# A spectral mask from one VectorE reduction with absolute values, in place of ScalarE's absolute value and VectorE's maximum

### What is the reference?

```python
def _block(x, ...):                      # L = 4 of them, THR = 0.01
    xn = _ln(transpose(x, (0, 2, 3, 1)), ln1w, ln1b)
    xf = rfft2(xn, axes=(1, 2), norm='ortho')
    o1r, o1i = relu(complex product of xf with w1, plus b1)
    o2r, o2i = complex product of (o1r, o1i) with w2, plus b2
    mask = ((abs(o2r) > THR) | (abs(o2i) > THR)).astype(o2r.dtype)
    o2r = o2r * mask
    o2i = o2i * mask
    xs = irfft2(complex(o2r, o2i), s=(H, W), axes=(1, 2), norm='ortho')
    x = residual + transpose(xs, (0, 3, 1, 2))
    h = gelu(_ln(x, ln2w, ln2b) @ mw1 + mb1, approximate=False)
    return x + h @ mw2 + mb2
```

### Which lines change?

ScalarE no longer writes absolute values. VectorE reduces o2 over its real and imaginary part with the larger absolute value, and writes that into the mask buffer, which is now a ring of three in the same memory. VectorE then compares as before.

```diff
+        def mask_of(j):
+            return mag[:, j % 3 // 2, :, j % 3 % 2]
...
                 def masked(n, j):                       # GpSimd
-                    before, mask = N_CHUNK * n, mag[:, j % 2, :, 0]
+                    before, mask = N_CHUNK * n, mask_of(j)
...
                 def masks(n, j):                        # VectorE
                     before = N_CHUNK * n
-                    k, top = chunk(j), mag[:, j % 2, :, 0]
-                    dve.wait_ge(s_mag, before + j + 1)
-                    V.tensor_tensor(top[:, 0:k], top[:, 0:k], mag[:, j % 2, 0:k, 1], ALU.max).then_inc(s_top, 1)
+                    k, top = chunk(j), mask_of(j)
+                    dve.wait_ge(s_o2, before + j + 1)
+                    if before + j >= 3:
+                        dve.wait_ge(s_masked, before + j - 2)
+                    V.tensor_reduce(top[:, 0:k], o2[:, j % 3, 0:k].rearrange("p k r c -> p k c r"), AX.X, ALU.max,
+                                    apply_absolute_value=True).then_inc(s_top, 1)
                     dve.wait_ge(s_top, 2 * (before + j) + 1)
                     V.tensor_scalar(top[:, 0:k], top[:, 0:k], THR, None, ALU.is_gt).then_inc(s_top, 1)
...
-                def magnitude(n, t):                    # ScalarE
-                    before, j = N_CHUNK * n, t - 2
-                    if 0 <= j < N_CHUNK:
-                        k = chunk(j)
-                        act.wait_ge(s_o2, before + j + 1)
-                        if j == 0 and n:
-                            act.wait_ge(s_sq_read, squares_before(SETS * (n - 1) - 1, 1, 1) + 1)
-                        if j >= 2:
-                            act.wait_ge(s_masked, before + j - 1)
-                        A(mag[:, j % 2, 0:k], o2[:, j % 3, 0:k], ACT.Abs).then_inc(s_mag, 1)
...
-                    parts(n, q, 0, other, other, magnitude, other)
```

More of the change, by code:

```diff
@@ L1087, in afno_layers @@
         s_fh, s_xf, s_mix1, s_o1, s_mix2, s_o2 = (sem(n) for n in ("fh", "xf", "mix1", "o1", "mix2", "o2"))
-        s_mag, s_top, s_masked, s_sym, s_ends = (sem(n) for n in ("mag", "top", "masked", "sym", "ends"))
+        s_top, s_masked, s_sym, s_ends = (sem(n) for n in ("top", "masked", "sym", "ends"))
         s_ih, s_iy = sem("ih"), [sem("iy_dve"), sem("iy_act")]
@@ L1519, in spectrum @@
                         A(xf[:, 0:cols], bank[0][:, 0:cols], ACT.Copy).then_inc(s_xf, 1)
-                def magnitude(n, t):
-                    before, j = N_CHUNK * n, t - 2
-                    if 0 <= j < N_CHUNK:
-                        k = chunk(j)
-                        act.wait_ge(s_o2, before + j + 1)
-                        if j == 0 and n:
-                            act.wait_ge(s_sq_read, squares_before(SETS * (n - 1) - 1, 1, 1) + 1)
-                        if j >= 2:
-                            act.wait_ge(s_masked, before + j - 1)
-                        A(mag[:, j % 2, 0:k], o2[:, j % 3, 0:k], ACT.Abs).then_inc(s_mag, 1)
-                def other(n, i):
-                    pass
                 def backward(n, i):
@@ L1606, in _ @@
                     parts(n, q, 1, inverse, forward, spectrum, backward)
-                    if q == BACKWARD_SLOT // 4 - 1:
-                        parts(n, q, 1, other, other, magnitude, other)
                     if mlp:
@@ L1618, in _ @@
                             square(*strip)
-                    if q != BACKWARD_SLOT // 4 - 1:
-                        parts(n, q, 1, other, other, magnitude, other)
                     parts(n, q, 2, inverse, forward, spectrum, backward)
@@ L1623, in _ @@
                         mlp_delta(Q - 1)
-                    parts(n, q, 2, other, other, magnitude, other)
                     parts(n, q, 3, inverse, forward, spectrum, backward)
-                    parts(n, q, 3, other, other, magnitude, other)
                     if q == 12:
```

### What did one profiled run look like?

One profiled execution on the slowest core, in us unless ns is written; L12 is line 12 of the kernel. 1 busy time (PEld: TensorE's weight loads), 2 busy tenths in 40 slices (PEclk: granted clock), 3 DMA queues, 4 the chain that ended last, 5 costly groups with the idle time before them and its releaser, 6 DMA issues. The chain is left out here.

```text
span 3583.9 us, 53035 instructions
## 1 busy us (share of the span) xinstructions
PE 3266.5 (91%) x18285; PEld 1967.2 (55%) x18285; DVE 2413.5 (67%) x4148; ACT 2339.5 (65%) x3749; POOL 1656.8 (46%) x1389
## 2 busy tenths in 40 slices
PE   6946699999999999998999999999999999979689
PEld 2735464646474646464646464646464646334257
DVE  4956676767676667666767677677767674536677
ACT  3955576767676767677767676766666666646468
POOL 4445545454646454545454545555454543210242
PEclk7968899999999999999999999999999999989889
DMA  9850001010101010313120101111111111356898
GB/s 327 271 183 24 30 30 64 32 65 30 65 30 65 30 65 30 118 48 141 48 89 30 65 30 65 36 65 41 54 42 53 42 53 42 141 188 189 263 300 239
DMA packets 250281, 334.10 MB, mean 93 GB/s; under 512 B 22304, under 2 KB 195616, under 8 KB 242608
## 3 DMA queue, kind: packets, MB, share of 16 engines
q1 hardware_dynamic: 241664, 315.29, 26.0%
q0 software_dynamic: 7904, 15.57, 1.6%
q10 hardware_dynamic: 464, 0.02, 0.0%
HBM read 188.06 MB, written 142.74 MB: 92 GB/s over the span
## 5 line engine op out<-in xcount | busy, mean ns | idle before, releaser
L1546 ACT ACTIVATE images<-a_wide,a_up_b 128x1024 f32<-128x1024 f32 x512 | 569.0, 1111 | 137.0 <-PE a_wide L1728 135.6
L1728 PE MATMUL a_wide<-images 64*128 64x512 f32 x2048 | 579.9, 641 | 37.0 <-ACT images L1546 36.3
L1308 POOL TENSOR_TENSOR images<-a_o,a_mag 128x256 f32<-128x256 f32 (+1 forms) x512 | 365.1, 738 | 389.3 <-DVE a_mag L1410 389.3
L1739 PE MATMUL a_result<-images 128*64 128x512 f32 x2048 | 495.9, 604 | 32.5 <-DVE images L1421 32.3
L1266 POOL TENSOR_TENSOR images<-images,a_stat 128x512 f32<-128x512 f32 x256 | 268.5, 1050 | 520.1 <-DVEq L1455 503.0
L1393 DVE TENSOR_TENSOR a_o<-a_bank,a_mix_b 128x512 f32<-128x512 f32 (+1 forms) x272 | 181.4, 667 | 257.3 <-PE a_bank L1685 253.5
L1703 PEld LDWEIGHTS a_bank<-a_dft_h,a_g 128*128 128x128 f32 x2080 | 272.4, 191 | 129.0 <-issue 129.0
L1685 PEld LDWEIGHTS a_bank<-a_mix,a_o 128*128 128x128 f32 x2080 | 253.6, 192 | 152.8 <-issue 131.3
L1685 PE MATMUL a_bank<-a_mix,a_o 128*128 128x128 f32 x2080 | 299.1, 286 | 8.2 <-DVE a_o L1393 4.2
L1739 PEld LDWEIGHTS a_result<-images 128*64 128x64 f32 x2048 | 128.0, 136 | 314.1 <-issue 291.1
L1440 DVE TENSOR_REDUCE a_stat<-a_sq 128x16 f32<-128x1024 f32 x240 | 290.6, 1211 | 9.3 <-ACT a_sq L1580 8.3
(11 more groups left out here) (204 smaller groups left out, 6235.2 us busy)
## 6 DMA issues: line engine op xcount, KB each, us to landing
rows<-images SPq DMA_DIRECT2D x112, 512.0 KB, 2.8
images<-rows SPq DMA_DIRECT2D x105, 512.0 KB, 4.3
box_xc<-in_x SPq DMA_DIRECT2D x16, 1024.0 KB, 16.2
box_x<-in_x SPq DMA_DIRECT2D x64, 256.0 KB, 4.3
turned<-box_o SPq DMA_DIRECT2D x64, 256.0 KB, 3.6
images<-turned SPq DMA_DIRECT2D x16, 1024.0 KB, 12.4
planes<-box_work SPq DMA_DIRECT2D x64, 256.0 KB, 3.6
box_xc<-planes SPq DMA_DIRECT2D x16, 1024.0 KB, 19.0
```

The lines of the kernel that those rows point to most:

```text
L1308: ins = G.tensor_tensor(y[n % 2][:, :, to].rearrange("p c k -> p k c"), o2[:, j % 3, lo:4, r], mask[:, lo:4], ALU.mult)
L1546: A(hidden[:, i % 2, j], wide[:], ACT.Gelu, bias=up_b2[:, l, j:j + 1]).then_inc(s_hid, 1)
L1728: mm = M(wide[:, half * BANK:(half + 1) * BANK], up_fold[cs, l, j * P:(j + 1) * P], yc[cs, i % 2], start=True, stop=True)
L1739: mm = M(result[half * C:(half + 1) * C, :], down[:, l, j, :], hidden[:, i % 2, j, half * BANK:(half + 1) * BANK], start=j == 0, stop=j == ...
```

### What were the times without the change?

| | |
|---|---|
| median of three runs | 3583.87 us |
| span of the profiled execution | 3583.9 us |
| TensorE matmuls busy | 3266.5 us (91%), 18285 instructions |
| VectorE busy | 2413.5 us (67%), 4148 instructions |
| ScalarE busy | 2339.5 us (65%), 3749 instructions |
| GpSimd busy | 1656.8 us (46%), 1389 instructions |

### What was predicted before the run?

The prediction took TensorE to set the pace in the spectrum stage, where the change acts. Gains of 1 us in the first stage and about 3 us in waits behind the spectrum stages gave 3580 us, between 3570 and 3589.

### What happened to the run time?

The kernel needs nearly the same time, 0.14% less.

The changed kernel takes 3578.9 us (median of 20 runs, 3576.51 to 3583.39), against 3584.14 us for the kernel before, timed beside it (20 runs, 3582.78 to 3586.71). The ratio is 0.9986, with a 95% interval from 0.9979 to 0.9992: 5.2 us, or 0.14%, faster. The profiled execution has a span of 3574.7 us.

The account below looks back on a forecast made before the run.

Parts of the forecast that it names:

- The step that nothing is gained while TensorE is full: Spectrum stage: the mask chain is off TensorE's path, so 256 chunks of 0.62 us less ScalarE work give nothing there.
- The term of 1 us: First spectrum stage, no MLP work beside it: one operation and handover less before the last product gives about 1 us.
- The term of about 3 us: Stretches behind the spectrum stage: an earlier ScalarE may give back a tenth of TensorE's GELU and residual waits, about 3 us.
- The estimate of 610 ns for the reduction: VectorE's mask reduction: 512 elements take half the row sum's 1,212 ns for 1,024, about 610 ns; load about the same.
- The rival: Reduction costs twice the estimate, delaying residual and normalisation 0.6 us in some 80 chunks: 3596 us; slower by over 0.2%: 0.11.
- About 160 us taken off ScalarE: Whole kernel: removing the absolute value, 0.62 us a chunk, takes about 160 us from ScalarE.
- The total of 3580 us: Whole kernel: 1 us and about 3 us of gain summed to 3580 us; chance 0.67 for within 0.2%.

### Why was the prediction right in its total and wrong in its terms?

The main cause of the 5.2 us is ScalarE's time in three of the sixteen passes; it carries about 3.7 us. In the spectrum stages of the first, eighth and ninth pass, ScalarE also fills a buffer with the next images (2.0 us) and squares it (1.06 us), which it does in no other spectrum stage. The absolute value (0.6 us) was one more operation in ScalarE's fixed order there, and the eviction that TensorE's second mix needs came that much later. With the absolute value gone, TensorE's waits for that eviction fell from 4.0 to 1.9 us. What shows it: with an unread operation of the same 0.62 us put back on ScalarE in those three passes alone, 51 operations, these waits were 4.1 us and the kernel took 3582.72 us; with it put back in the other thirteen, 221 operations, they stayed at 1.9 us and the kernel took 3579.06 us, against 3578.5 to 3578.9 us for the changed kernel. With ScalarE freed but VectorE's maximum kept as an operation with two inputs (and the absolute value left out), 3.5 us of the gain were there (3580.48 us); with the reduction alone and ScalarE's work kept, nothing was (3583.82 us, against 3584.01 us).

- **The step that nothing is gained while TensorE is full.** Right where it is full, and now shown: the spectrum stage of the middle of the kernel keeps TensorE busy 67.00 of 67 us before and after, while ScalarE drops from 46.22 to 38.07 us, and 104 us of ScalarE's work put back in thirteen passes cost nothing that could be measured. The failing was to take one such stage as the pattern of the others, and to look only at which results TensorE waits for: in three passes the absolute value held TensorE up, and not by its result but by its place in ScalarE's program.
- **The term of 1 us: in the first spectrum stage the last product comes earlier.** This term failed. TensorE's wait for GpSimd's last product with the mask was 4.6 us before and after; taking the absolute value out of that chain left it alone. From the start of VectorE's last eviction to the end of its last comparison it takes 2.55 us before (370.25 to 372.80 us) and 2.57 us after (366.60 to 369.17 us): the absolute value of the last chunk ran partly beside the mask of the chunk ahead of it, and two reductions of 0.68 us in place of two maxima of 0.42 us took back the rest. The gain in the first stage was larger, 2.7 us (60.49 to 57.80), and lay elsewhere: 0.96 us less waiting for ScalarE's eviction of the first mix (1.96 and 0.88 us became 1.45 and 0.43 us), 0.94 us less for VectorE's eviction of the second mix (4.18 to 3.24 us), and 0.92 us less busy time of TensorE (48.00 to 47.08 us) at a mean granted clock of 0.97 in place of 0.94. Only the first of the three is ScalarE's time: with its operations put back in three passes it returned (1.98 and 0.95 us), and the other two did not (3.24 and 47.07 us).
- **The term of about 3 us: an earlier ScalarE gives back a tenth of the waits for the GELU and the residual.** This term failed too, and the sum did not follow from it: a tenth of 36.3 and 32.3 us is 6.9 us, not 3. TensorE's waits for ScalarE's GELU were 36.3 us before and 36.4 us after, those for VectorE's residual 32.3 and 31.7 us. They lie in stretches without a mask, and a ScalarE that idles more in the spectrum stage does not enter them any earlier, which is argued and was not tried by itself. In its place passes eight and nine gave 1.45 us together (360.58 to 359.13 us), of which 1.2 us is the two stops of 0.58 us for ScalarE's eviction.
- **The estimate of 610 ns for the reduction, half of the row sum's 1,212 ns.** It took 684 ns; the halving also halved a fixed part. From 1,212 ns for 1,024 elements and 684 ns for 512, the estimate is 1.03 ns for an element and about 156 ns for the fixed part. VectorE's load stayed as forecast, 2413.5 and 2413.1 us, because the maximum's mean of 645 ns already held its long executions (416 ns in the median). The rival, a reduction at twice the estimate and a time of 3596 us, did not come.
- **About 160 us taken off ScalarE.** The 272 operations took 164 us by their own durations, as forecast, but ScalarE's busy time fell by 129 us, because neighbouring operations overlap in the trace: one absolute value ran from 1562.87 us for 0.61 us, and the next eviction began at 1563.39 us.
- **The total of 3580 us, 4 us faster.** The measured 3578.9 us came from other places than the two that were summed, so the agreement owes something to chance: two terms of 1 and 3 us gave nothing, and stops that were not in the sum gave the gain.

One thing stays open: the rest, 1.9 us. Between the kernel with ScalarE freed alone and the full change lie 1.95 us of time (3580.48 and 3578.53 us, with intervals that overlap) and 2.3 us of the Fourier part in one profile. The kernels with ScalarE's operations put back also stayed 1.9 us under the kernel before (3582.11 against 3584.01 us in all passes, 3582.72 against 3584.57 us in three), and the interval of each ratio holds 1, though much the same size came three times. In the traces there are two places for it: VectorE's eviction in the first stage, 0.94 us, and the stretch behind the wait for the last product, where the granted clock was 0.92 in the changed kernel and 0.85 with ScalarE freed alone. Whether VectorE's reduction brings the clock back earlier there, or whether those executions drew a later rise, was not settled. Nor were the three passes tried one by one.

### What carries over to other kernels?

Where one engine is full in the typical stage, as TensorE is here, work taken off its neighbours is worth nothing there; look for the few stages that differ (the first, with no second stream of work, and those with an extra copy or a fill) and list the bottleneck engine's waits of those alone. The neighbour's operation that matters is the one that stands in its program between a long extra and the eviction that the bottleneck asks for. An agreement in the total is no proof of the terms: here a load put back by passes told which of them carried the time.

### What did the runs show of the hardware that was not expected?

VectorE's operations were held up beside GpSimd according to their form. A timeline of the kernel before:

```profile
1565.73 2.32 POOL L1291 TENSOR_TENSOR images<-images,a_upper 128x960 f32<-128x960 f32 x1
1565.92 2.41 DVE L1408 TENSOR_TENSOR a_mag<-a_mag 128x256 f32<-128x256 f32 x1
```

The maximum, 0.42 us in the median, was finished only some 0.3 us after GpSimd's operation. Of 272 executions each, the maximum of two SBUF inputs was above 1 us 25 times and the comparison (one input, one scalar) 21 times, each time beside a GpSimd operation that had started earlier and ended 0.05 to 0.28 us before. The reduction never was above 1 us in any of the kernels that had it, though in the changed kernel 30 of its 272 executions started beside a GpSimd operation of over 2 us (at most 693 ns). VectorE's eviction with one input from PSUM and one from SBUF never was either (at most 0.69 us). But the hold-up moved on: in the changed kernel, with the reduction ahead of it, the comparison was above 1 us 42 times. The Trainium skill, page "SBUF — State Buffer", section "Who interferes with whom", states that a VectorE instruction with two SBUF inputs contends with a GpSimd instruction that reads SBUF, that tensor_scalar can contend in its two-port modes, and that tensor_reduce on trn2 never does; by these three the traces agree, with the counts of this paragraph.

The page "VectorE: DVE Perf Modes" of the Trainium skill, section "The perf-mode tier table", lists tensor_reduce at 1x alone. The trace agrees: each further element cost 1.03 ns, and none of the 256 executions with 512 elements took under 0.6 us.

Where TensorE's clock was low moved from run to run, with the same waits in the stage: the first spectrum stage took 57.80 us at a mean granted clock of 0.97 in the changed kernel and 59.00 us at 0.95 with the load in thirteen later passes, with TensorE's stops for the two evictions alike to 0.02 us (5.12 and 5.13 us). From 315.4 to 318.8 us the granted clock was 0.50 in the latter and 1.00 in the former. The last mix ahead of the wait for the last product (8 matmuls) took 2.05 us in the kernel before and 1.13 us in the changed one, close to the two to one of the clock's two levels, 1.2 and 2.4 GHz:

```profile
368.16 2.05 PE L1685 MATMUL a_bank<-a_mix,a_o 128*128 128x128 f32 x8 [2.16 <-DVE a_o L1393]
365.43 1.13 PE L1671 MATMUL a_bank<-a_mix,a_o 128*128 128x128 f32 x8 [2.06 <-DVE a_o L1397]
```

The place of the lower clock alone made 1.2 us between two first stages with the same work, so a difference of 1 to 2 us between single profiles of such a kernel proves little.
